# Second product of an FFN put out by token, with the weights moving, from the third unit on

## The diff under test

From unit 2 on (`TOK_FIRST`) the second product takes h as the stationary operand, 128 tokens at a time, and moves the weights: h_hi against high and low weights side by side (512 columns), h_lo against the high weights (256 columns), which gives y by token in four PSUM banks, one for each tile of 128 tokens. Each bank holds two halves; VectorE adds the second half to an input by token (`y_first`), then the first half (`y_second`). GpSimd makes that input from the normalised rows in SBUF, with scale, shift and bias spread over the partitions by one more DMA (`input_rows`); for the last block it adds x as well. `y_add` and `to_tokens` remain for units 0 and 1 only. The second turn, to channels, moves one step later, and two `h_low` move ahead of the `x_low` beside them.

```diff
+TOK_FIRST = 2
+XT_STEP = 5
...
+        r = Region(pre_at, 16 * KB)
+        lnt = r.put("lnt", [P, NBLK - 1, 3, C], F32)
+
+        yk = yt[:].rearrange("p c n -> p (c n)").rearrange("p (t c) -> p t c", c=C)
+
+        def xr(v):
+            return th[:, (v % 2) * GTT:(v % 2 + 1) * GTT]
+
...
-            return (2, 0)[c] if v == 0 else y_bank(v % 2) + c
+            if v == 0:
+                return (2, 0)[c]
+            return y_bank(v % 2) + c if v <= TOK_FIRST else 6 + c
+
+        def y_tok(t):
+            return psum[:, 2 + t, 0:C], psum[:, 2 + t, C:2 * C]
...
+                    if n == 6:
+                        sp.wait_ge(q2t_ps, NT)
+                        sp.dma_start(lnt[:].rearrange("p i j c -> p (i j c)"), lnb.partition_broadcast(P)).then_inc(ln_in, 16)
...
+            def shifts():
+                pool.wait_ge(ln_in, 16)
+                nc.gpsimd.tensor_tensor(lnt[:, :, 1], lnt[:, :, 1], lnt[:, :, 2], ALU.add).then_inc(shift_ready, 1)
+
+            def input_rows(v):
+                d = v // 2
+                n = GTT * (v - TOK_FIRST)
+                last = d == NBLK - 1
+                for t in range(GTT):
+                    pool.wait_ge(xn_ready, n + t + 1)
+                    nc.gpsimd.tensor_tensor(xr(v)[:, t], xn[v % 2][:, t], lnt[:, d - 1, 0], ALU.mult).then_inc(xr_step, 1)
+                for t in range(GTT):
+                    pool.wait_ge(xr_step, n + t + 1)
+                    if v == TOK_FIRST and t == 0:
+                        pool.wait_ge(shift_ready, 1)
+                    ins = nc.gpsimd.tensor_tensor(xr(v)[:, t], xr(v)[:, t], lnt[:, d - 1, 1], ALU.add)
+                    ins.then_inc(xr_ready, 1)
+                if last:
+                    m = (v - 2 * (NBLK - 1)) * GTT
+                    for t in range(GTT):
+                        pool.wait_ge(xr_ready, n + t + 1)
+                        nc.gpsimd.tensor_tensor(xr(v)[:, t], xr(v)[:, t], xt1[:, m + t], ALU.add).then_inc(xr_out, 1)
+
+            shifts()
+            for v in range(TOK_FIRST, UNITS):
+                input_rows(v)
...
-                    if m == 4 and u + 1 < UNITS:
+                    if m == XT_STEP and u + 1 < UNITS:
                         x_full(u + 1, 0)
-                    if m == 5 and u + 1 < UNITS:
+                    if m == XT_STEP + 1 and u + 1 < UNITS:
                         x_full(u + 1, 1)
...
+            def y_first(u, t):
+                n = GTT * (u - TOK_FIRST) + t
+                if t == GTT - 1:
+                    dve.wait_ge(y_step, (u + 1) * HK)
+                else:
+                    dve.wait_ge(yk_ps, (GTT - 1) * (u - TOK_FIRST) + t + 1)
+                dve.wait_ge(xr_out if u >= UNITS - 2 else xr_ready, (n if u < UNITS - 2 else n - GTT * (UNITS - 2 - TOK_FIRST)) + 1)
+                nc.vector.tensor_tensor(yk[:, t], y_tok(t)[1], xr(u)[:, t], ALU.add).then_inc(yk_half, 1)
+
+            def y_second(u, t):
+                n = GTT * (u - TOK_FIRST) + t
+                dve.wait_ge(yk_half, n + 1)
+                ins = nc.vector.tensor_tensor(xn[u % 2][:, t] if u >= UNITS - 2 else yk[:, t], y_tok(t)[0], yk[:, t], ALU.add)
+                ins.then_inc(out_ready if u >= UNITS - 2 else yk_ready, 1)
+
+            def yk_stats(u, t):
+                dve.wait_ge(yk_ready, GTT * (u - TOK_FIRST) + t + 1)
+                n = u * LN_STEPS + 2 * t
+                nc.vector.bn_stats(stats[:, t], yk[:, t]).then_inc(ln_step, 1)
+                dve.wait_ge(ln_step, n + 1)
+                nc.vector.bn_aggr(mv[:, t], stats[:, t]).then_inc(ln_step, 1)
...
+                rows = tok if u < TOK_FIRST else yk
                 for t in range(GTT):
-                    nc.vector.tensor_scalar(xn[g][:, t], tok[:, t], mv[:, t, 0:1], rstd[:, t:t + 1],
+                    nc.vector.tensor_scalar(xn[g][:, t], rows[:, t], mv[:, t, 0:1], rstd[:, t:t + 1],
                                             ALU.subtract, ALU.mult).then_inc(xn_ready, 1)
-
-            def out_add(u, t):
-                g = u % 2
-                dve.wait_ge(tok_ps, 2 * u + t // 2 + 1)
-                nc.vector.tensor_tensor(xn[g][:, t], tok[:, t], xt1[:, g * GTT + t], ALU.add).then_inc(out_ready, 1)
...
             for u in range(1, UNITS):
                 i, g = divmod(u, 2)
                 more = i + 1 < NBLK
-                y_add(u - 1, 0)
-                y_add(u - 1, 1)
-                if u + 1 < UNITS:
+                if u - 1 < TOK_FIRST:
+                    y_add(u - 1, 0)
+                    y_add(u - 1, 1)
                     h_low(u, 0)
                     for t in range(GTT):
                         if t == 2:
                             h_low(u, 1)
                         y_stats(u - 1, t)
+                elif u + 1 < UNITS:
+                    for t in range(GTT):
+                        y_first(u - 1, t)
+                    y_second(u - 1, 0)
+                    y_second(u - 1, 1)
+                    h_low(u, 0)
+                    y_second(u - 1, 2)
+                    y_second(u - 1, 3)
+                    for t in range(GTT):
+                        if t == 2:
+                            h_low(u, 1)
+                        yk_stats(u - 1, t)
+                else:
+                    for t in range(GTT):
+                        y_first(u - 1, t)
+                    y_second(u - 1, 0)
+                    y_second(u - 1, 1)
+                    h_low(u, 0)
+                    y_second(u - 1, 2)
+                    y_second(u - 1, 3)
+                    for m in range(1, HK):
+                        h_low(u, m)
+                if u + 1 < UNITS:
                     newton(u - 1)
                     h_low(u, 2)
                     x_hat(u - 1)
@@ -965,10 +1055,10 @@
                         else:
                             w_low(i + 1, 2 * g)
                     h_low(u, 4)
+                    h_low(u, 5)
                     x_low(u + 1, 0)
-                    h_low(u, 5)
+                    h_low(u, 6)
                     x_low(u + 1, 1)
-                    h_low(u, 6)
                     if more:
                         if u == 1:
                             w_low(1, 2)
@@ -976,17 +1066,9 @@
                         else:
                             w_low(i + 1, 2 * g + 1)
                     h_low(u, 7)
-                else:
-                    h_low(u, 0)
-                    h_low(u, 1)
-                    for t in range(GTT):
-                        out_add(u - 1, t)
-                    for m in range(2, HK):
-                        h_low(u, m)
-            y_add(UNITS - 1, 0)
-            y_add(UNITS - 1, 1)
             for t in range(GTT):
-                out_add(UNITS - 1, t)
+                y_first(UNITS - 1, t)
+                y_second(UNITS - 1, t)
 
...
+            def mm2_tok(u, k):
+                i = u // 2
+                n = u * HK + k
+                if k == 0:
+                    pe.wait_ge(wlo_ready, 4 * i)
+                pe.wait_ge(hlo_ready, n + 1)
+                for t in range(GTT):
+                    ts = slice(t * P, (t + 1) * P)
+                    if k == 0 and u > TOK_FIRST:
+                        if u - 1 >= UNITS - 2:
+                            pe.wait_ge(out_ready, t + 1)
+                        else:
+                            pe.wait_ge(yk_ready, GTT * (u - 1 - TOK_FIRST) + t + 1)
+                    for h in (h_hi, h_lo) if k == 0 else (h_lo, h_hi):
+                        if h is h_hi:
+                            mm = nc.tensor.matmul(psum[:, 2 + t], h[:, n % RING, ts], w2s[i % 2][:, k].rearrange("p a c -> p (a c)"),
+                                                  start=(k == 0), stop=(k == HK - 1))
+                        else:
+                            mm = nc.tensor.matmul(y_tok(t)[0], h[:, n % RING, ts], w2s[i % 2][:, k, 0], start=False, stop=False)
+                    if t == GTT - 1:
+                        mm.then_inc(y_step, 1)
+                    elif k == HK - 1:
+                        mm.then_inc(yk_ps, 1)
+
             def to_tokens(u):
                 pe.wait_ge(yt_ready, CK * (u + 1))
-                if u == UNITS - 1:
-                    pe.wait_ge(out_ready, GTT)
                 for t in range(GTT):
                     for c in range(CK):
                         mm = nc.tensor.transpose(tok[:, t, c * P:(c + 1) * P], yt[:, c, t * P:(t + 1) * P], ident[:])
@@ -1183,17 +1287,18 @@
             mm2(0, 6)
             mm2(0, 7)
             for u in range(1, UNITS):
+                step2 = mm2 if u < TOK_FIRST else mm2_tok
                 mm1(u, 0)
                 mm1(u, 1)
-                to_tokens(u - 1)
+                if u - 1 < TOK_FIRST:
+                    to_tokens(u - 1)
                 for m in range(2, HK):
                     mm1(u, m)
-                    mm2(u, m - 2)
-                    if m == 4 and u + 1 < UNITS:
+                    step2(u, m - 2)
+                    if m == XT_STEP and u + 1 < UNITS:
```

(11 more changed lines are left out.)

## The program it belongs to

```python
def _block(x, w1, b1, w2, b2):
    h = jax.nn.gelu(jnp.einsum('bsd,hd->bsh', x, w1) + b1, approximate=False)
    return jnp.einsum('bsh,dh->bsd', h, w2) + b2 + x
...
for i in range(N_BLOCKS):                 # 6; HIDDEN 1024, DIM 256
    x = _block(x, W1[i], B1[i], W2[i], B2[i])
    if i < N_BLOCKS - 1:
        x = _layernorm(x, LN_G[i], LN_B[i])
return x
...
x = x + _L0_ffn_ref(_L0_cond_ref(...), ...)
x = x + _L1_ffn_ref(_L1_cond_ref(...), ...)
```

## Where the time went without the edit

| | |
|---|---|
| time, median of 3 runs | 401.73 us |
| profiled execution, its own time | 399.48 us |
| its span on the core | 397.7 us |
| mean granted clock of TensorE, share of full | 0.965 |
| TensorE busy with matmuls | 333.8 us (84%) |
| weight loads busy | 260.9 us (66%) |
| VectorE busy | 274.9 us (69%) |
| ScalarE busy | 262.2 us (66%) |
| GpSimd busy | 75.4 us (19%), all in the first third of the span |
| `mm2` matmuls (line 1101) | 384 with h_hi, 192 with h_lo, 512 columns each |
| turns of y (line 1112) | 96, in eights |

### Profiler output for the unedited kernel

The page is one execution under the profiler, slowest core; times in us unless marked ns, Lnnn a source line. Parts: engine busy times, 40 slices in busy tenths (PEclk is TensorE's granted clock), DMA queues, the critical chain, the costliest instruction groups (busy, mean ns, idle before and its releaser), DMA issues.

```text
span 397.7 us, 4688 instructions
## 1 busy us (share of the span) xinstructions
PE 333.8 (84%) x1561; PEld 260.9 (66%) x1563; DVE 274.9 (69%) x596; ACT 262.2 (66%) x377; POOL 75.4 (19%) x85
## 2 busy tenths in 40 slices
PE   0002697369999988999999999999999999999994
PEld 0001234215777866888888888888888888888883
DVE  4999988996556945866758586675948668493423
ACT  4896788978996772674847568385666847556541
POOL 1656896682911000000000000000000000000000
PEclk9999999658999996999999999999999999999999
DMA  7800102000100033011110201111030110000101
GB/s 233 325 2 1 54 1 89 19 0 1 54 0 2 0 105 107 0 58 50 53 53 21 87 2 53 53 54 53 0 104 5 53 54 0 2 0 0 56 0 53
DMA packets 7486, 18.44 MB, mean 46 GB/s; under 512 B 803, under 2 KB 4131, under 8 KB 7206
## 3 DMA queue, kind: packets, MB, share of 16 engines
q1 hardware_dynamic: 7168, 17.96, 13.3%
q10 hardware_dynamic: 294, 0.19, 0.3%
HBM read 17.10 MB, written 1.05 MB: 46 GB/s over the span
## 4 chain that ended last, share of the span: by engine, by line
PE 72%; DVE 11%; ACT 8%; issue 3%; DMA 3%; POOL 1%; ACTq 0%; DVEq 0%; POOLq 0%
PE psum L1083 30%; PE psum L1101 30%; PE psum L1129 3%; PE psum L1112 2%; PE psum L1039 2%; DMA condb<-cond_dram 1%; PE psum L1040 1%; PE psum L1060 1%; DMA stage<-w_dram 1%; DVE sums L697 1%; DVE eu L717 1%; ACT sums L439 1%; ACT eu L451 1%; DVE sums L686 1%; DVE sums L687 1%
## 5 line engine op out<-in xcount | busy, mean ns | idle before, releaser
L499 ACT ACTIVATE gs<-psum,cols 128x512 f32<-128x512 f32 x96 | 66.2, 690 | 93.6 <-PE psum L1083 93.3
L1101 PE MATMUL psum<-h_hi,w2s 128*128 128x512 f32 x384 | 119.8, 393 | 3.4 <-DVE h_lo L806 3.4
L1083 PE MATMUL psum<-xt_hi,w1s 128*128 128x512 f32 x384 | 121.6, 398 | 0.0
L806 DVE TENSOR_TENSOR h_lo<-gs,h_hi 128x512 fp32r<-128x512 f32 x96 | 66.4, 692 | 46.8 <-ACT h_hi L507 45.7
L1101 PEld LDWEIGHTS psum<-h_hi,w2s 128*128 128x128 f32 x384 | 72.1, 189 | 19.3 <-DVE h_lo L806 4.5
L1083 PEld LDWEIGHTS psum<-xt_hi,w1s 128*128 128x128 f32 x384 | 70.9, 190 | 13.8 <-issue 0.2
L1101 PE MATMUL psum<-h_lo,w2s 128*128 128x512 f32 x192 | 75.5, 393 | 0.0
L1083 PE MATMUL psum<-xt_lo,w1s 128*128 128x512 f32 x192 | 75.3, 392 | 0.0
L507 ACT CAST h_hi<-gs 128x512 fp32r<-128x512 f32 x96 | 59.6, 622 | 2.8
L1083 PEld LDWEIGHTS psum<-xt_lo,w1s 128*128 128x128 f32 x192 | 36.3, 189 | 7.7
L1101 PEld LDWEIGHTS psum<-h_lo,w2s 128*128 128x128 f32 x192 | 36.3, 189 | 7.7
(11 more groups left out here) (122 smaller groups left out, 437.4 us busy)
## 6 DMA issues: line engine op xcount, KB each, us to landing
stage<-w_dram SPq DMA_DIRECT2D x24, 512.0 KB, 3.7
w0raw<-w_dram SPq DMA_DIRECT2D x2, 1024.0 KB, 12.4
kt<-k_ch_dram SPq DMA_DIRECT2D x4, 256.0 KB, 6.1
x_tok<-x_tok_dram SPq DMA_DIRECT2D x1, 1024.0 KB, 8.8
out_dram<-xn SPq DMA_DIRECT2D x8, 128.0 KB, 1.8
condb<-cond_dram ACTq DMA_DIRECT2D x1, 128.0 KB, 5.8
b02b<-b_dram SPq DMA_DIRECT2D x1, 128.0 KB, 10.1
cols<-cols_dram ACTq DMA_DIRECT2D x1, 44.0 KB, 2.8
```

Source lines behind the costliest of these rows:

```text
L499: nc.scalar.activation(gs[:, n % RING], psum[:, n % 2], ACT.Gelu, bias=col(COL_B1, (u // 2) * HK + m)).then_inc(g_ready, 1)
L806: nc.vector.tensor_tensor(h_lo[:, n % RING], gs[:, n % RING], h_hi[:, n % RING].bitcast(F32), ALU.subtract).then_inc(hlo_ready, 1)
L1083: mm = nc.tensor.matmul(psum[:, n % 2], w1s[i % 2][:, c, part, m * P:(m + 1) * P], x[g][:, c], start=(c == 0 and part == 0 and x is xt_hi) ...
L1101: mm = nc.tensor.matmul(psum[:, y_bank(g) + c], w2s[i % 2][:, k, part, c * P:(c + 1) * P], h[:, n % RING], start=(k == 0 and part == 0 and ...
```

## Timing with the edit

Run time went up by 2.6%.

The changed kernel takes 411.63 us (median of four runs: 408.74, 408.92, 414.34, 414.69) against 401.82 us (401.57 to 402.12) beside it. The ratio is 1.026, 95% interval 1.017 to 1.035: slower, though the interval does not exclude a loss of under 2%.

A forecast was written before the change was run, and what follows sets the result against it. TensorE was taken to bound the changed part, never idle from 170 to 380 us: 401.7 - 8.9 (turns, tail) + 3.5 (short matmuls) + 2.0 (waits for VectorE) = 398.3 us, range 394.5 to 405.0.

The forecast's parts named there:

- The turns of y go, 7.8 us in nine units.: TensorE's chain: the eight turns of y in each unit, 0.87 us, are removed; nine inside units are worth 7.8 us.
- The tail shortens by 1.1 us.: After the last matmul: 3.6 us before the stores becomes about 2.5, as three of four token tiles are added earlier.
- Eight matmuls in place of six cost 3.5 us.: Second product on TensorE: four 256-column matmuls too short to hide a weight load; 2.4 to 6.6 us over 80 steps, 3.5 taken.
- The feared loss: TensorE: a load occupying nearly its recorded 0.19 us, 35 ns more behind 320 short matmuls, adds 11 us; about 408 us.
- Waits for the third h_lo cost 2 us.: VectorE ends that h_lo at about 10.0 us, TensorE wants it at 9.6; 2 to 3.5 us in nine units, 2 taken.
- GpSimd is idle there and hides its share.: GpSimd, beside VectorE's added additions and later statistics: its share of the new work is hidden, with no cost in the sum.

## Review

### Why the prediction was wrong

Forecast was 398.3 us, 3.4 less than before, in a range of 394.5 to 405.0; measured are 411.63 us against 401.82, and about 9 us more at like clocks. The forecast set a gain of 8.9 us (no more turns of y on TensorE, a shorter tail) against 3.5 us for eight matmuls in place of six and 2 us of waits for VectorE.

**The main cause is that VectorE comes too late with h_lo from unit 3 on** (the low part of h, for which each step of the second product waits): a unit takes 24.27 us, against 23.13 in a kernel where both reasons for this are taken away and 23.55 before the change. One reason is GpSimd, which makes the input by token at the same time: beside it the same subtraction takes 1.23 us instead of 0.69, normalising 2.22 instead of 1.38. The other is VectorE's eight additions and its order, in which the third h_lo stands behind the small instructions of the reciprocal root. With GpSimd's work cut to 8 columns and nothing else changed, a unit took 23.77 us and the kernel 406.22 us. With only the third h_lo moved ahead of the root, a unit took 24.15 us and the kernel 412.92 us. With both, and the load of scales and shifts issued earlier, a unit took 23.13 us, TensorE waited for no h_lo from unit 2 on, and the kernel took 399.7 us, against 400.0 for the kernel before beside it. So how the 1.14 us a unit divide depends on which is mended first: GpSimd is worth 0.50 us while the third h_lo is late, and 1.02 us (24.15 to 23.13) once it is not. The kernels with 8 columns leave the input by token out of y but for these columns; they show what it costs and are no remedy.

Point by point, per unit from the lengths of units in the traces:

- *The turns of y go, 7.8 us in nine units.* Right: a unit with no waits is 0.42 us shorter than before, which is 0.87 for the turns less 0.45 for the added matmuls.
- *The tail shortens by 1.1 us.* Right in kind, under-sized: from the last matmul to the end it is 6.2 us before (391.5 to 397.7) and 4.4 after (408.2 to 412.5), 1.8 less.
- *Eight matmuls in place of six cost 3.5 us.* Right in kind: 0.45 us a unit make 4.5 us in ten units, and a step of the second product took 1.41 us instead of 1.36. The matmul behind a short one (256 columns) starts 0.11 to 0.12 us after it, the one behind a long one (512) 0.23 to 0.24 us after it. The feared loss, a load that occupies its recorded 0.19 us, did not come. The forecast had named it as the strongest way to slower, at about 408 us (its own terms, 398.3 and 11, make 409.3); that the measured time lies near this is luck, for the loss came another way. (The Trainium skill, TensorE: Matmul & The Clock Gate, section LDWEIGHTS, gives the time of a load in ns as its columns divided by 1.2; from this I estimate 107 ns for 128 columns. The 0.11 us behind a short matmul are in keeping with it, but moving 256 columns would take as much, at half of the 0.23 us for 512, so no run here tells the two apart.)
- *Waits for the third h_lo cost 2 us.* Mis-sized. Counted like the forecast, from the recorded end of the unit before (263.54 us), that h_lo ended after 10.0 us, as forecast, and TensorE wanted it at 9.5, where the forecast said 9.6. But the forecast took 0.2 us a unit; the wait is 0.56 us, and with the slower matmuls behind it it is worth 0.64 us a unit (23.77 - 23.13), 5.1 us in the eight units that have it.
- *"GpSimd is idle there and hides its share."* This step failed. It put GpSimd's work at nothing. GpSimd had the time, and no instruction of VectorE is seen waiting for its result; but while it works, VectorE's instructions take longer. That costs 0.50 us in each of eight units and 1.0 more in unit 9, 5.0 us. Between the two kernels with the third h_lo moved, the one with GpSimd in full and the one with 8 columns, the same units differ by 9.1 us.
- *Not thought of: the load of scales, shifts and biases.* It is issued just ahead of a weight chunk, for which ScalarE then waited 7.3 us. With the load alone issued earlier, units 1 and 2 together fell from 59.4 to 56.5 us, at 10.2 us of half clock in both: about 2.9 us are the load's. The time did not fall (413.14 us): the GpSimd addition that follows the load then ran beside VectorE in unit 0 and took 1.8 us back, and the 1.1 us left are less than the runs scatter.

The sum from the start of unit 3, in us: -7.8 for the turns, 4.1 for matmuls in nine units, 5.1 and 5.0 for the late h_lo, -1.8 for the tail, together 4.6. The profiled runs show 222.0 us against 217.4, 4.6 more. Units 1 and 2 took 57.2 us in the kernel with GpSimd on 8 columns against 53.8 before, with 6.8 us of half clock in both: 3.4 more, of which about 2.9 are the load's and 0.45 the matmuls' in unit 2. This makes 8.0 of the about 9 us at like clocks; where the last 1 us lies is not shown. The profiled execution of the changed kernel has in addition more half clock: 10.2 us in unit 1, which makes it 35.27 us, and 37.5 us ahead of unit 0 instead of 20.5. Open is why the latter differs from run to run (20.5 us in the profile of before, 30 to 37 in those of the changed kernels): no run was made on it, and whether the change makes it likelier is not settled.

### What to carry to other kernels

GpSimd is no free engine for work on SBUF while VectorE is near the critical path: cost a moved operation also by what it adds to every VectorE instruction that runs beside it. When a change shortens the bottleneck engine's stage, lay its new deadlines beside the other engines' finish times, one instruction after the other, and multiply every lateness by the number of stages; where two late results follow each other, mending the first alone can leave the stage almost as long as it was (24.15 us instead of 24.27 here), and the worth of each depends on whether the other is mended. A new load has a place in the queue: look at what stands behind it, and at what its landing sets off.

### What the runs showed of the hardware

- A VectorE subtraction of 128 x 512 with both inputs in SBUF took 0.69 us alone, 1.23 us beside GpSimd operations of 128 x 256, and 3.03 us when it began 0.44 us into one GpSimd addition of 2.93 us (129.39 and 128.95 us, in the kernel with the earlier load): it ended 0.54 us after that addition. At half its rate it would have taken 1.4 us, so it was held back. (GpSimd's recorded lengths are rough.) The Trainium skill, SBUF — State Buffer, section Who interferes with whom, says that a VectorE instruction with two SBUF inputs contends with a GpSimd instruction that reads SBUF, and that one of the two is blocked until the other ends. The 3.03 us agree.
- It went the other way too. In the kernel with GpSimd on 8 columns one such product, which otherwise took 0.2 to 0.3 us, began 0.16 us ahead of three VectorE subtractions in a row and ended 0.06 us after the last of them, 2.65 us long:

```profile
270.12 2.65 POOL L444 TENSOR_TENSOR th<-xn,lnt 128x8 f32<-128x8 f32 x1
```

```profile
270.28 0.68 DVE L855 TENSOR_TENSOR h_lo<-gs,h_hi 128x512 fp32r<-128x512 f32 x1
270.88 1.22 DVE L842 TENSOR_TENSOR w1s<-stage,w1s 128x1024 fp32r<-128x1024 f32 x1
272.01 0.68 DVE L855 TENSOR_TENSOR h_lo<-gs,h_hi 128x512 fp32r<-128x512 f32 x1
```

- The normalising, one tensor in SBUF with two scalars per partition, took 1.38 us for four tiles of 128 tokens from SBUF alone and 2.22 us beside GpSimd; from PSUM, before the change, 1.89 us. So reading SBUF would have been a gain of 0.5 us. The statistics, which ran while GpSimd was idle, kept their 0.4 us.
- Both sides lose: beside VectorE GpSimd's addition of 128 x 256 took 1.2 us. Four of its products of that shape in a row took 2.77 us, 0.7 each, in the stretch from 154 us on in which VectorE was idle for want of weights:

```profile
153.98 2.77 POOL L444 TENSOR_TENSOR th<-xn,lnt 128x256 f32<-128x256 f32 x4
```
